# First attention, heads 0 to 7: the mask leaves the score matmuls for the exponential's bias and a GpSimd index selection

### Which function is being tuned?

```python
qh = (q @ Wq.T + bq) ...; kh = (k @ Wk.T + bk) ...; vh = (v @ Wv.T + bv) ...
logits = jnp.einsum('bhqd,bhkd->bhqk', qh, kh) / jnp.sqrt(jnp.float32(DK))
logits = jnp.where(causal_mask[None, None, :, :], logits, neg_inf)
logits = jnp.where(mask[:, None, None, :] != 0, logits, neg_inf)
alphas = jax.nn.softmax(logits, axis=-1)
context = jnp.einsum('bhqk,bhkd->bhqd', alphas, vh)
...
x = x + jnp.tanh(g_xattn[0]) * (context @ Wo.T + bo)
```

### What was edited?

For quarters 0 and 1 (heads 0 to 7) the transposed scores are written by four matmuls without the mask matmul in front. The padding comes in as a per-partition bias of the exponential, from a column for each batch that is built once. Future keys are set to zero in p by a GpSimd index selection (one for each quarter, 100 x 400), and the product with v for heads 0 to 7 waits for it. Quarters 2 and 3 and the S scores stay as they were.

```diff
+        CUT = (0, 1)
+        pad_column, turned_mask = sb("pad_column", [T, B]), sb("turned_mask", [T, B], I32)
+        turned_here, column_built, p_cut = sem("turned_here"), sem("column_built"), sem("p_cut")
...
                 sp.dma_start(keep["mask"][:, :], ap["mask"]).then_inc(mask_here, 16)
+                sp.dma_start(turned_mask[:, :], ap["maskT"]).then_inc(turned_here, 16)
...
-                    masked(ST[n % len(ST)], pad_lhs[t % SLOTS][:, :], keep["causal_rhs"], QUARTER * r,
-                           lambda head: ks[u][:, head, cols], lambda head: qs[u][:, head, cols]).then_inc(st_mm, 1)
+                    if r in CUT:
+                        for j in range(QUARTER):
+                            last = nc.tensor.matmul(ST[n % len(ST)][0:T, j * T:(j + 1) * T], ks[u][:, QUARTER * r + j, cols],
+                                                    qs[u][:, QUARTER * r + j, cols], start=True, stop=True,
+                                                    skip_group_check=True)
+                    else:
+                        last = masked(ST[n % len(ST)], pad_lhs[t % SLOTS][:, :], keep["causal_rhs"], QUARTER * r,
+                                      lambda head: ks[u][:, head, cols], lambda head: qs[u][:, head, cols])
+                    last.then_inc(st_mm, 1)
 
                 def weighted_v(t, h):
-                    pe.wait_ge(p_ready, 4 * t + 2 * h + 2)
+                    if 2 * h in CUT:
+                        pe.wait_ge(p_cut, len(CUT) * t + 2 * h + 2)
+                    else:
+                        pe.wait_ge(p_ready, 4 * t + 2 * h + 2)
...
-                    nc.scalar.activation(p[r][:, :, :].rearrange("p j n -> p (j n)"), ST[n % len(ST)][0:T, 0:4 * T],
-                                         ACT.Exp).then_inc(p_ready, 1)
+                    out = p[r][:, :, :].rearrange("p j n -> p (j n)")
+                    if r in CUT:
+                        if t == 0:
+                            act.wait_ge(column_built, 1)
+                        nc.scalar.activation(out, ST[n % len(ST)][0:T, 0:4 * T], ACT.Exp, bias=pad_column[:, t:t + 1])\
+                            .then_inc(p_ready, 1)
+                    else:
+                        nc.scalar.activation(out, ST[n % len(ST)][0:T, 0:4 * T], ACT.Exp).then_inc(p_ready, 1)
...
+                dve.wait_ge(turned_here, 16)
+                dve.tensor_scalar(pad_column[:, :], turned_mask[:, :], 0.0, NEG, ALU.is_equal, ALU.mult).then_inc(column_built, 1)
...
+                def cut_future(t, r):
+
+                    pool.wait_ge(p_ready, 4 * t + r + 1)
+                    pool.affine_select(p[r][:, :, :], p[r][:, :, :], [[0, QUARTER], [-1, T]], ALU.is_ge, 0.0,
+                                       base=T - 1, channel_multiplier=-1).then_inc(p_cut, 1)
...
                         between(t, 2 * half + 1, piece)
+                        if t < B and half == 0:
+                            for n in CUT:
+                                cut_future(t, n)
                         if half == 0:
                             for k in range(min(W_STEPS, w_done(t)), min(W_STEPS, w_done(t + 1))):
                                 quantise_weights(pool, w4, k, w_scaled, w_chain)
```

More of the change, by code:

```diff
@@ L1985, in host_arrays @@
          "ctxT": rows(i["ctx_1024"].transpose(2, 0, 1)), "mask": rows(i["mask_BxS2_if1"][:, :T]),
+         "maskT": rows(i["mask_BxS2_if1"][:, :T].T),
          "g_xattn": i["g_xattn"], "g_ffn": i["g_ffn"]}
@@ L2021 @@
     arrays = {n: np.asarray(a) for n, a in host_arrays({n: np.asarray(a) for n, a in inputs.items()}).items()}
-    by_batch = {"x": (0, OWN // G), "ctx0": (0, OWN // G), "ctxT": (1, OWN), "mask": (0, OWN)}
+    by_batch = {"x": (0, OWN // G), "ctx0": (0, OWN // G), "ctxT": (1, OWN), "mask": (0, OWN), "maskT": (1, OWN)}
     cores = [{n: np.ascontiguousarray(np.roll(a, -by_batch[n][1] * core, axis=by_batch[n][0])) if n in by_batch else a
```

### What did one profiled run look like?

One profiled execution on the slowest core, in us unless ns is written; L12 is line 12 of the kernel. 1 busy time (PEld: TensorE's weight loads), 2 busy tenths in 40 slices (PEclk: granted clock), 3 DMA queues, 4 the chain that ended last, 5 costly groups with the idle time before them and its releaser, 6 DMA issues. The chain is left out here.

```text
span 664.7 us, 13449 instructions; the slowest of 8 cores (660.4 to 664.7 us)
## 1 busy us (share of the span) xinstructions
PE 491.3 (74%) x4835; PEld 420.6 (63%) x4835; DVE 486.5 (73%) x1090; ACT 422.1 (64%) x746; POOL 232.4 (35%) x251
## 2 busy tenths in 40 slices
PE   3748998889999999898828999975600018488884
PEld 3637887778888887666618999964600017256662
DVE  4626798988787877556455764899999976577971
ACT  3326878777878788755514654986975853467561
POOL 2313336777677764112200005445003932600000
PEclk9877999999999999999968999999855559558997
DMA  5898888776758575517335000000160018474000
GB/s 132 171 191 187 196 195 212 156 159 145 182 118 181 112 166 126 88 41 128 69 76 172 0 1 1 0 1 7 34 153 13 0 33 150 67 148 95 8 8 12
DMA packets 47979, 65.42 MB, mean 98 GB/s; under 512 B 15366, under 2 KB 44395, under 8 KB 45963
## 3 DMA queue, kind: packets, MB, share of 16 engines
q1 hardware_dynamic: 46427, 63.28, 44.4%
q10 hardware_dynamic: 1488, 1.29, 0.7%
HBM read 46.57 MB, written 17.95 MB: 97 GB/s over the span
## 5 line engine op out<-in xcount | busy, mean ns | idle before, releaser
L913 DVE TENSOR_REDUCE b_S<-b_S 100x8 f32<-100x800 f32 x64 | 63.6, 994 | 26.3 <-PE b_S L542 26.3
L732 ACT CAST b_qs<-b_ST 16x400 bf16<-16x400 f32 x128 | 56.0, 483 | 38.6 <-PE b_ST L569 37.7
L73 PE MATMUL c_P<-late 128*128 128x400 f32 x288 | 58.3, 357 | 15.5 <-ACT up L1215 15.5
L73 PEld LDWEIGHTS c_P<-late 128*128 128x128 f32 x288 | 53.6, 194 | 19.9 <-ACT up L1215 18.0
L741 ACT ACTIVATE b_p<-b_ST 100x400 f32<-100x400 f32 x128 | 57.3, 500 | 8.9 <-PE b_ST L542 8.1
L1067 POOL TENSOR_TENSOR b_rstd<-b_ve,neg_half 100x1 f32<-100x1 f32 x32 | 17.8, 557 | 113.8 <-DVE b_ve L974 113.8
L73 PE MATMUL c_P<-late,w_gate_high 128*128 128x400 f32 x192 | 52.4, 355 | 4.4 <-DVE late L1293 4.4
L78 PE MATMUL c_P<-ident,part 128*128 128x128 f32 x5 | 1.9, 423 | 62.9 <-DVE part L1377 37.3
L539 PE MATMUL b_S<-b_pad_rhs,ones_ident 101*100 101x400 bf16 x128 | 44.1, 344 | 5.3 <-issue 5.3
L542 PEld LDWEIGHTS b_S<-b_ks,b_qs 96*100 96x100 bf16 x512 | 43.5, 130 | 6.3
L542 PEld LDWEIGHTS b_ST<-b_qs,b_ks 112*100 112x100 bf16 x512 | 42.5, 127 | 6.1
(11 more groups left out here) (331 smaller groups left out, 1660.7 us busy)
## 6 DMA issues: line engine op xcount, KB each, us to landing
b_qs<-scratch_q SPq DMA_DIRECT2D x16, 400.0 KB, 8.1
scratch_k<-b_kp SPq DMA_DIRECT2D x8, 600.0 KB, 6.3
b_ks<-scratch_k SPq DMA_DIRECT2D x8, 600.0 KB, 7.5
scratch_q<-b_qp SPq DMA_DIRECT2D x7, 600.0 KB, 4.4
b_ks<-scratch_k SPq DMA_DIRECT2D x8, 400.0 KB, 8.8
b_qs<-scratch_q SPq DMA_DIRECT2D x16, 200.0 KB, 5.8
scratch_xn1T<-xnT SPq DMA_DIRECT2D x28, 100.0 KB
up<-scratch_xn1T SPq DMA_DIRECT2D x7, 400.0 KB, 7.5
```

What stands on the lines that cost most here:

```text
L73: last = nc.tensor.matmul(out, left[a](c), right[b](c), start=(n == 0), stop=(n == len(terms) - 1))
L732: nc.scalar.copy(qs[t // G % 2][STACK:ROWS, HALF * h + 4 * b:HALF * h + 4 * b + 4, t % G * T:(t % G + 1) * T], ST[(4 * t + 2 * h) % len(ST ...
L913: dve.tensor_reduce(top.rearrange("p (a j) -> p a j", a=2), SC[:, :, 0:4 * T].rearrange("p a (j n) -> p a j n", n=T), AX_X, ALU.max)\
```

### What were the times without the change?

| | |
|---|---|
| time, median of 3 runs | 666.38 us (664.95 to 667.8) |
| profiled execution, time | 666.64 us |
| profiled execution, span of the slowest core | 664.7 us (cores 660.4 to 664.7) |
| granted TensorE clock, mean of the cores | 0.873 to 0.880 |
| busy: TensorE, VectorE, ScalarE, GpSimd | 491.3, 486.5, 422.1, 232.4 us |

### What was expected?

TensorE was taken to bound the first attention. From 666.4 us, 5.5 us came off for the removed mask matmuls and 1.5 us was added for GpSimd's selections, giving 662.4 us, range 654 to 674 us.

### What happened to the run time?

The edit cost 0.9% of the run time.

The kernel became slower: 672.77 us median (669.32 to 675.55, 8 runs) against 666.98 us for the kernel before in the same sessions. The ratio is 1.009, with a 95% interval of 1.0065 to 1.0114, so about 6.0 us more. The profiled execution took 672.01 us, its slowest core (6) spans 670.3 us.

What follows compares the result with a forecast made beforehand.

Steps and rivals of the forecast that it cites:

- 2 x 0.17 x 32 = 10.9 us leave TensorE's queue.: First attention: two mask matmuls removed per batch, each costing 0.17 us of start spacing, over 32 batches: 10.9 us.
- I count half: 5.5 us: First attention: TensorE already waits for ScalarE's copy of b_o_sb, so only 5.5 of 10.9 us reach the end.
- The 9.1 us: First attention: TensorE's predicted total wait for ScalarE's copy of b_o_sb, 11 times in 250 us.
- The exponential keeps its size.: ScalarE, first attention: the exponential was to stay the same size, so no time was charged for it.
- 0.8 us as an estimate between two bounds: GpSimd: one 100 x 400 selection takes 0.8 us, between 0.43 and 1.56 us; 1.6 us a batch.
- 1.5 us charged for GpSimd overrunning: GpSimd, four-quantisation-step batches: only 0.72 us idle, normalised rows delayed about 0.9 us, ScalarE slack similar; 1.5 us over the stage.
- the strongest rival: Selections at 3.1 us a batch delay later exponentials, 13 us against 5.5, ending at 674 us; slower by over 0.5%: chance 0.23.
- nothing for the product with v: TensorE's product with v, first attention: comes most of a batch later, so the selection was charged 0 us there.

### Why was the prediction wrong?

The forecast was 662.4 us, faster by 4 us; the kernel took 672.77 us against 666.98 us, a ratio of 1.009 (1.0065 to 1.0114). The main cause of the measured outcome: what was added to ScalarE and GpSimd lies on paths for which TensorE waits, and costs more than the removed matmuls return. In 31 batch periods of a core at full clock, the removal alone took 268.1 us to 264.2 us (3.9 us less), the bias adds 2.5 to 3.0 us (264.2 to 267.2 without the selection, 267.7 to 270.2 with it), the selection adds 3.0 to 3.5 us (267.2 to 270.2, or 264.2 to 267.7). Together that is 2.1 us more. With bias and selection both left out the kernel took 664.85 us, ratio 0.9949: the removal alone is a gain of about 3.4 us, and the two additions cost about 9.4 us of time on top of it (1.009 against 0.9949). 6.0 us of these 9.4 are in the periods (264.2 to 270.2); the rest goes with the granted clock, as the last point below says. A period here is one batch, from one copy of the attention output to the next, of which each core has 32.

Point by point:

- *"2 x 0.17 x 32 = 10.9 us leave TensorE's queue."* Right by the spacing of the starts. Two banks of scores took 0.71 us from start to the next bank and take 0.37 us, so 0.34 us a batch.
- *"I count half: 5.5 us", since TensorE waits for ScalarE's copy of the attention output.* The mechanism was right, the size too high: 3.9 us of periods arrived with the removal alone. TensorE's waits for that copy rose from 5.6 to 8.5 us, for the normalised output b_on from 8.0 to 8.9 us. The short periods of 7.3 us gained nothing. (The 9.1 us that the prediction reads as these waits are those of the weight load; the matmul's own in that stretch were 5.2 us, 9 times. No row gave the half; that it came within 1.6 us is luck in part.)
- *"The exponential keeps its size."* This is the step that failed first. With a bias column as operand an exponential of 100 x 400 takes 591 ns, without it 504 ns, and left out in the changed kernel it took 502 ns. Two of them stand in front of the very copy that the prediction had named as the limit; cast to copy grew from 1.68 to 1.87 us, TensorE's waits for the copy to 12.3 us, in 20 batches where it had been 10. Leaving the bias out brought the ratio from 1.009 to 1.0042. The Trainium skill states this in "ScalarE: Activation LUTs", section "What ACT_TABLE_LOAD costs": each per-partition pointer operand adds about 93 ns to an ACTIVATE. The trace agrees, with 87 ns.
- *The selection: 0.8 us as an estimate between two bounds, and 1.5 us charged for GpSimd overrunning in the batches with four quantisation steps.* A selection measured 0.54 us, better than assumed. In the batch looked at it used up GpSimd's 0.72 us of idle time and moved the inverse deviation from 6.75 to 6.82 us after the copy, and TensorE's wait for the normalised rows was 1.9 us, no more than before (1.9 us on one core, 4.9 us on another). So neither the 1.5 us nor the strongest rival (1.56 us a selection, 13 us in all) came about there; the selection's cost lay elsewhere, as the next point says.
- *"... and nothing for the product with v, which comes most of a batch later."* This is the second step that failed. The selection is queued behind a GpSimd operation that, once in four batches, waits for the variance of the next group. In one such batch p was there at 196.59 us, the selection started at 201.81 us, and TensorE stood 0.54 us. It stood so five times within the 31 periods, 2.7 us in all, and on six of the eight cores once more for 0.96 to 0.98 us ahead of the first of them. Moving the two selections ahead of that wait, with nothing else changed, brought the 31 periods from 270.2 down to 267.4 us and the ratio to 1.0027; with no selection at all the periods take 267.2 us. The Trainium skill says in "Perfetto Trace Analysis", section "Tensor Engine Instruction (MATMUL, LD_WEIGHTS)", that ScalarE, VectorE and GpSimd are strict FIFOs. The trace agrees: GpSimd stood idle for 1.35 us with p ready, and took up the selection only behind the operations that stood in front of it, 5.2 us after p was there.
- *The clock was not in the sum at all.* The period sums at full clock explain 2.1 us of the 6.0. The rest goes with the granted clock: in two profiles of the changed kernel five of eight cores were at half clock (0.50, the 1.2 GHz level) for 3.4 us or more during the first attention, with periods 1.6 to 4.0 us longer in the first of them, and the time is that of the slowest core. That core's 31 periods took 274.2 us, where those of the slowest core of the kernel before, on which no core fell, took 268.5 us. On one of the five, TensorE had been busy 1.54 of the 3.3 us ahead of the fall, with waits of 0.49 us for VectorE's residual and 1.35 us for b_on in it. The kernel before has in this batch only the longer one (1.40 us), and no fall behind it. In the profiles of the changed kernel (two) and of the one without the bias, all 24 cores have both waits in this batch, and on 12 of them the clock fell within 0.5 us of the end of the second. In the other five profiles 2 of 40 cores have both, without a fall behind them, and on 3 cores it fell there without the first. So the pair of waits goes with a good part of the falls, but what exactly brings one on is open. It is not one of the parts alone: over all cores and executions the median granted clock was 0.876 before and 0.871 to 0.872 after, and it was back at 0.875 both with bias and selection left out (the lighter queue alone) and with the mask matmuls put back (the additions alone). With one of the additions left out, or the selections moved, it stayed at 0.872 to 0.873.

The other half of the change, the missing mask matmuls, is worth 2.5 us of periods with the additions in place (272.7 to 270.2), and no difference in time that can be measured (1.0099 with the matmuls put back, 1.0087 for the changed kernel on the same chip): there the granted clock takes the gain back, 0.875 against 0.872.

### What carries over to other kernels?

Work moved off the busiest engine pays only where that engine isn't already waiting for another one; read first which engine ends its waits, and then price every added operand and instruction on that engine's chain, a bias column included. Before work is put in a queue that runs in order, look at what stands ahead of it for a wait on something unrelated: here the same two instructions cost 3.0 us of periods behind such a wait and 0.2 us ahead of it. A change that gives TensorE less work between its waits, and more to wait for, can also cost granted clock, and the time is that of the slowest of eight cores; so compare cores at full clock to find a cause, and all cores to find the time.

### What did the runs show of the hardware?

- A per-partition bias operand makes an exponential of 100 x 400 from PSUM 87 ns longer (591 against 504 ns).
- GpSimd's index selection in place on 100 x 400 float32 takes 544 ns; a scalar operation with two steps on 128 x 384 takes 1,500 ns beside it in the same queue.
- The 31 batch periods of one kernel agree to 0.1 or 0.2 us on most cores at full clock, and between two profiles of the changed kernel, while its whole time scatters by some 6 us (669.32 to 675.55). What varies are the start of the first attention (first copy at 61.4 to 65.3 us in the kernel before, 64.7 to 67.1 us in the changed one) and the stretches at half clock (0.50 granted for 3.4 us at a time or more).
- The granted clock (0.50 against 1.00) can fall without a long idle gap: on one core TensorE had been busy 1.54 of the 3.3 us before, with 1.35 us as the longest wait. The same wait alone (1.40 us) had no fall behind it in the kernel before.
